# Down products of the experts with tokens on partitions, routing weights applied by VectorE in the sum into the stream

## The chip, the core and the metric

The kernel runs on one core of a Trainium2 chip. The metric is the device time of one launch in microseconds (us). In the text PE is TensorE's matmul pipe, PEld its weight loads, DVE is VectorE, ACT is ScalarE, POOL is GpSimd and SP the engine that issues the transfers. Each engine works through its own queue in order and waits on semaphores for the others.

## What is computed

Eight transformer-like blocks over 8 sequences of 256 tokens with 128 channels. Four of the blocks are mixtures of experts, and the change touches these alone. The first kind (blocks 2 and 4) has one shared expert and seven routed ones with 352 hidden units:

```python
def _expert(x, wg, wu, wd):
    return jax.nn.silu(x @ wg) * (x @ wu) @ wd
...
shared_out = _expert(x, shared_gate, shared_up, shared_down)
logits = x @ Wr * routing_bias
probs = jax.nn.sigmoid(logits)
scores, idx = jax.lax.top_k(probs, TOPK)
scores = scores / scores.sum(-1, keepdims=True)
...
for e in range(n_exp):
    combined = combined + _expert(xf, routed_gate[e], routed_up[e], routed_down[e]) * weights[:, e:e + 1]
return shared_out + combined.reshape(b, s, d)
```

The second kind (the second halves of blocks 6 and 8) has eight routed experts with 256 hidden units, the two best by a softmax over their scores. In both, the result is added to the residual stream x.

## The kernel before

The stream lies in SBUF as XALL, tokens on partitions, and is worked on in NPAIR = 4 pairs of sequences, 512 tokens (NT = 4 tiles of 128) each. `experts(call)` is called four times: calls 0 and 1 are the first kind, calls 2 and 3 the second. In a call the loops run over pairs p, experts e and chunks of hidden units: nch = 3 chunks (128, 128, 96 units) in the first kind, 2 chunks of 128 in the second. `ge` counts experts over all pairs (32 in a call), `g` counts chunks (96 or 64 in a call), and `u` is the chunk within its pair. The order of every engine's queue is the order in which the code of that engine is written; no scheduler moves anything.

For a chunk g, PE forms gate and up products with hidden units on partitions and the pair's 512 tokens as columns (`hidden(g)`, lines 811 to 813: three products in a split precision for each of the two, six of 512 columns in all). ACT takes the silu of the gate half into `m_sg` (line 914). DVE multiplies this by the routing weight of the expert (line 1002, not for the shared expert) and then by the up half into `m_hid` (line 1005, `gated(g)`). PE then forms the down product (`down(g)`, line 831), two chunks later in its queue: `down(g - 2)` stands behind `hidden(g)`. Its fixed operand is the down matrix, its moving operand the 512 token columns of `m_hid`, in fp32 (two instructions), and all chunks of a pair add up in PSUM bank 5, with channels on partitions.

The routing weights are computed by DVE with tokens on partitions: moments and `apply_norm` for the next pair, then `split_ht`, `scale_logits`, `compare`, `rank` and `routes`, spread over the chunks by the constants AT_STATS to AT_ROUTE. As the hidden units stand on partitions and the tokens along the columns, the weights have to get there: `routes` splits them into a high and a low part (`RWHI`, `RW`, lines 989 to 993), PE transposes these (`turn_routes`, line 796), ACT copies them out (`take_routes`, line 902), and for each weighted expert PE spreads its row over 128 partitions by a product with a selector (`weigh(ge)`, line 822), behind `hidden` of its first chunk.

At the end of a pair ACT copies bank 5 to `m_yT` (lines 921 and 933), PE transposes it back (`turn_output`, line 839), and DVE adds it to XALL (`add_output`, line 1013). In the second kind POOL has added the block's other half (YALL) to XALL before that (line 1067). ACT and POOL also split the next expert's gate and up weights into a high and a low part (`high`, line 880, and line 1061); `hidden` of its first chunk waits for them.

## Time and profile before

| | before |
|---|---|
| median of 3 runs (2277.34 to 2282.05) | 2280.62 us |
| the profiled execution, its own time | 2278.59 us |
| its span, first to last instruction | 2276.7 us |
| PE busy in the span | 1919.4 us (84%) |
| DVE busy | 1542.1 us (68%) |
| ACT busy | 1056.1 us (46%) |
| POOL busy | 385.9 us (17%) |
| TensorE clock granted, mean | 0.86 |

The span is the time that the profiler's rows cover. A row of the order of time gives the start, the duration, the engine, the line, and the output and inputs; a duration of PE contains the latency of the result, so what a product costs in a dense stretch is read from the distance of the starts and not from the duration. Idle time of an engine before a row stands in brackets with the work that ended it. The granted clock is 1.00 at TensorE's higher level (2.4 GHz) and 0.50 at its lower one (1.2 GHz).

### The profile page before, as it was taken

To read this page: it belongs to the slowest core of one execution; us is meant where nothing else is said; L and a number is where in the kernel's file an instruction comes from. 1 tells how busy PE (TensorE), PEld (TensorE's weight loads), DVE (VectorE), ACT (ScalarE), POOL (GpSimd) and SP (SyncE) were. 2 spreads that over 40 slices of the span, in tenths; PEclk is the share of its full clock that TensorE was granted. 3 is DMA by queue.
4 is the path that set the end of the run, shared out by engine and by line. 5 is a ranking of instruction groups with operands and counts; after the bars stand their busy time and mean duration, and the time that the engine had idled before them with its cause. 6 is when DMAs were issued, how large, how long until landed. Compare 5 with 4: busy or idle time off the path is not lost. (4 is left out here: it accounts for less than half of the span.)

```text
span 2276.7 us, 29278 instructions
## 1 busy us (share of the span) xinstructions
PE 1919.4 (84%) x10328; PEld 1143.6 (50%) x10328; DVE 1542.1 (68%) x2906; ACT 1056.1 (46%) x1619; POOL 385.9 (17%) x304
## 2 busy tenths in 40 slices
PE   6699987699987775799979987888787759997999
PEld 4466655466653343456545643444444435654555
DVE  4466654466656997666456648999999956663665
ACT  3334423344422230144434438989898823443443
POOL 1122211122213651200022220000000020001222
PEclk9899997799996787599979996767687559997999
DMA  4000000000001000000000000000000000000000
GB/s 171 0 1 1 1 1 0 0 1 0 1 13 44 0 0 0 1 1 2 1 1 1 1 1 1 1 1 1 1 1 1 1 1 2 1 2 1 5 5 10
DMA packets 5086, 15.78 MB, mean 7 GB/s; under 512 B 208, under 2 KB 4304, under 8 KB 4432
## 3 DMA queue, kind: packets, MB, share of 16 engines
q1 hardware_dynamic: 4944, 13.91, 1.6%
q8 instruction: 86, 1.41, 0.3%
q14 instruction: 56, 0.46, 0.1%
HBM read 12.86 MB, written 1.05 MB: 6 GB/s over the span
## 5 line engine op out<-in xcount | busy, mean ns | idle before, releaser
L914 ACT ACTIVATE SCR<-PS 128x512 f32<-128x512 f32 x320 | 190.9, 597 | 482.6 <-PE PS L813 482.3
L1002 DVE TENSOR_TENSOR SCR<-SCR,PS 128x512 f32<-128x512 f32 (+1 forms) x296 | 203.2, 687 | 279.8 <-ACT SCR L914 266.3
L811 PE MATMUL PS<-ROWS 128*128 128x512 f32 (+1 forms) x640 | 366.7, 573 | 3.3 <-DVE SCR L1005 3.3
L831 PE MATMUL PS<-SCR,W 128*128 128x512 f32 (+1 forms) x640 | 342.9, 618 | 1.6 <-DVE SCR L1005 1.6
L1061 POOL TENSOR_TENSOR ROWS<-W,ROWS 128x704 fp32r<-128x704 f32 (+1 forms) x128 | 192.4, 1503 | 605.6 <-ACT ROWS L880 605.6
L813 PE MATMUL PS<-ROWS 128*128 128x512 f32 (+1 forms) x640 | 258.7, 404 | 0.0
L812 PE MATMUL PS<-ROWS 128*128 128x512 f32 (+1 forms) x640 | 257.6, 402 | 0.0
L1005 DVE TENSOR_TENSOR SCR<-SCR,PS 128x512 f32<-128x512 f32 x320 | 219.5, 686 | 51.5 <-ACT SCR L914 41.4
L487 POOL TENSOR_TENSOR rstd<-var,minus_half 128x2 f32<-128x2 f32 x96 | 66.0, 705 | 1105.6 <-DVE var L470 1105.4
L499 PE MATMUL PS<-SCR 128*32 128x256 f32 (+1 forms) x3072 | 188.7, 374 | 3.9 <-DVE YALL L1869 3.7
L1275 ACT ACTIVATE SCR<-PS 128x768 f32<-128x768 f32 x128 | 103.8, 811 | 147.2 <-PE PS L1178 146.2
L811 PEld LDWEIGHTS PS<-ROWS 128*128 128x128 f32 (+1 forms) x640 | 121.5, 190 | 87.7 <-issue 64.7
L812 PEld LDWEIGHTS PS<-ROWS 128*128 128x128 f32 (+1 forms) x640 | 121.1, 189 | 78.9 <-issue 61.3
L1618 PE MATMUL PS<-W,SCR 128*128 128x128 f32 x384 | 91.1, 362 | 62.0 <-ACT SCR L1781 57.0
L831 PEld LDWEIGHTS PS<-SCR,W 128*128 128x128 f32 (+1 forms) x640 | 112.5, 191 | 55.1 <-issue 31.1
L499 PEld LDWEIGHTS PS<-SCR 128*32 128x32 f32 x3072 | 89.2, 120 | 101.0 <-issue 65.6
L813 PEld LDWEIGHTS PS<-ROWS 128*128 128x128 f32 (+1 forms) x640 | 120.3, 188 | 33.3 <-issue 0.3
L1375 DVE TENSOR_REDUCE M<-PS 128x2 f32<-128x256 f32 (+1 forms) x256 | 128.6, 549 | 12.2 <-PE PS L1148 11.8
L1618 PEld LDWEIGHTS PS<-W,SCR 128*128 128x128 f32 x384 | 60.5, 186 | 99.6 <-issue 89.5
L1573 PE MATMUL PS<-ROWS 32*128 32x128 f32 (+1 forms) x512 | 86.7, 428 | 19.6 <-DVE ROWS L1851 7.6
L1351 DVE SCALAR_TENSOR_TENSOR ROWS<-HIGH,W,PS 128x256 fp32r<-128x256 f32 x128 | 55.8, 477 | 63.8 <-ACT HIGH L1264 62.8
L1118 PE MATMUL PS<-HT,W 128*128 128x256 f32 x256 | 82.3, 452 | 17.2 <-DVE ROWS L1351 14.5
(277 smaller groups left out, 3323.6 us busy)
## 6 DMA issues: line engine op xcount, KB each, us to landing
W<-in_w SPq DMA_DIRECT2D x1, 4418.0 KB, 15.3
W<-in_w SPq DMA_DIRECT2D x1, 3072.0 KB, 9.7
W<-in_w SPq DMA_DIRECT2D x1, 2106.0 KB, 19.7
W<-in_w SPq DMA_DIRECT2D x1, 1484.0 KB, 22.7
XALL<-in_x SPq DMA_DIRECT2D x4, 256.0 KB, 4.7
out<-XALL SPq DMA_DIRECT2D x4, 256.0 KB, 2.3
W<-in_w SPq DMA_DIRECT2D x1, 456.0 KB, 3.6
```

What stands on the lines that cost most here:

```text
L499: last = nc.tensor.matmul(PS[first:first + VTILE, bk, cols], stationary, turned[hh][:, kt * SEQ:SEQ + kt * P], start=(i == 0 and kt == 0), ...
L811: mm(o, m_whi[ge % 2][:, a:a + m], m_hthi_t[p % 2], start=True, stop=False)
L812: mm(o, m_whi[ge % 2][:, a:a + m], m_htlo_t[p % 2], start=False, stop=False)
L813: last = mm(o, m_wlo[ge % 2][:, a:a + m], m_hthi_t[p % 2], start=False, stop=True)
L831: mm(bank(5), w(pre + "_down", u * D, D, rows=m), m_hid[0:m, g % 3, :], start=(u == 0), stop=(u == nu - 1)).then_inc(m_down, 1)
L914: A(m_sg[0:m, g % 3, :], PS[0:m, 1 + g % 2, :], ACT.Silu).then_inc(m_silu, 1)
L1002: then(TT(gate, gate, PS[0:m, 6 + e % 2, :], ALU.mult))
L1005: TT(m_hid[0:m, g % 3, :], gate, PS[0:m, 3 + g % 2, :], ALU.mult).then_inc(m_h, 1)
L1061: nc.gpsimd.tensor_tensor(m_wlo[ge % 2][:, 0:2 * hid], w(pre + "_gu", e * 2 * hid, 2 * hid), m_whi[ge % 2][:, 0:2 * hid].bitcast(F32), ALU ...
L1275: A(f_PT[n % 2], PS[:, 4:6, 0:CAUSAL], ACT.Exp, scale=SCALE_F).then_inc(f_p, 1)
L1375: last = reduce(M[:, 2 * (k % 2) + i, 2 * j:2 * j + 2], PS[:, first:first + 2, i * P:i * P + (i + 1) * P], AX, ALU.max)
L1618: last = nc.tensor.transpose(bank(6, i * P, i * P + P), h_S[(n - 2) % 3][:, hl, i * P:i * P + P], ident)
```

## The change

The two operands of the down product change places. `m_hid` is now the fixed operand, a tile of 128 tokens at a time, and the down matrix (128 columns) moves: four fp32 products of 128 columns for a chunk in place of one of 512. The result has tokens on partitions, in bank 5 for even and bank 6 for odd experts, and only the 2 or 3 chunks of one expert add up there. DVE then adds each expert's result into XALL, tile by tile, with the routing weight as a scalar of each partition (`accumulate(ge)`, a SCALAR_TENSOR_TENSOR; one plain addition for the shared expert). `weigh`, `turn_routes`, `take_routes`, `turn_output`, `add_output`, the copy to `m_yT`, the split of the weights and the first multiplication in `gated` are gone. `accumulate(ge)` stands in DVE's queue behind `gated` of the third chunk after the last one of that expert, and `down` of an expert's first chunk waits until `accumulate` of the expert two before has emptied its bank. POOL's addition of YALL now comes ahead of a pair's first `accumulate`: for pair 0 at ge = 1, for the next pair at e = 5.

```diff
                     def turn(p):
 
-                        if p >= 2:
-                            pe.wait_ge(x_out, p - 1)
+                        if p:
+                            pe.wait_ge(m_scaled, p)
                         transpose_xn(pe, p)
...
                     def down(g):
 
+                        ge, u = g // nch, g % nu
                         pe.wait_ge(m_h, g + 1)
-                        u = g % nu
-                        if u == 0 and g:
-                            pe.wait_ge(m_yt, g // nu)
-                        m = ch[u % nch][1]
-                        mm(bank(5), w(pre + "_down", u * D, D, rows=m), m_hid[0:m, g % 3, :], start=(u == 0), stop=(u == nu - 1)).then_inc(m_down, 1)
-
-                    def turn_output(p):
-
...
+                        if g % nch == 0 and ge >= 2:
+                            pe.wait_ge(m_acc, ge - 1)
+                        m = ch[g % nch][1]
                         for t in range(NT):
-                            last = nc.tensor.transpose(bank(0, t * P, t * P + P), m_yT[:, t * P:t * P + P], ident)
-                        last.then_inc(m_y, 1)
+                            last = mm(bank(5 + ge % 2, t * D, t * D + D), m_hid[0:m, g % 3, t * P:t * P + P], w(pre + "_down", u * D, D, rows=m),
+                                      start=(g % nch == 0 and t == 0), stop=(g % nch == nch - 1), skip_group_check=True)
+                        last.then_inc(m_down, 1)
 
                     turn(0)
                     logits(0)
                     for g in range(NPAIR * nu):
                         p, u = g // nu, g % nu
                         hidden(g)
-                        if g == 1:
-                            turn_routes(0)
-                        if first:
-                            if u % nch == 0 and u // nch >= skip:
-                                weigh(g // nch)
...
                         if g >= 2:
                             down(g - 2)
-                        if p and u == 3:
-                            turn_output(p - 1)
...
-                            if u == AT_ROUTES:
-                                turn_routes(p + 1)
                     down(NPAIR * nu - 2)
                     down(NPAIR * nu - 1)
-                    turn_output(NPAIR - 1)
...
                     def gated(g):
 
-                        p, e, m = g // nu, g // nch % 8, ch[g % nch][1]
-                        gate = m_sg[0:m, g % 3, :]
+                        m = ch[g % nch][1]
                         dve.wait_ge(m_silu, g + 1)
-                        if e >= skip:
-                            dve.wait_ge(m_wb, (8 - skip) * p + e - skip + 1)
-                            then(TT(gate, gate, PS[0:m, 6 + e % 2, :], ALU.mult))
                         if g >= 3:
                             dve.wait_ge(m_down, g - 2)
-                        TT(m_hid[0:m, g % 3, :], gate, PS[0:m, 3 + g % 2, :], ALU.mult).then_inc(m_h, 1)
-
-                    def add_output(p):
-
+                        TT(m_hid[0:m, g % 3, :], m_sg[0:m, g % 3, :], PS[0:m, 3 + g % 2, :], ALU.mult).then_inc(m_h, 1)
+
+                    def accumulate(ge):
+
+                        p, e = ge // 8, ge % 8
                         X = pair(XALL, p)
-                        dve.wait_ge(m_y, p + 1)
-                        if not first:
+                        dve.wait_ge(m_down, (ge + 1) * nch)
+                        if not first and e == 0:
                             dve.wait_ge(m_xy, p + 1)
-                        TT(X, bank(0).rearrange("p (t d) -> p t d", t=NT), X, ALU.add).then_inc(x_out, 1)
+                        if ge:
+                            dve.wait_ge(m_acc, ge)
+                        if e < skip:
+                            last = TT(X, bank(5 + ge % 2).rearrange("p (t d) -> p t d", t=NT), X, ALU.add)
+                        else:
+                            for t in range(NT):
+                                last = STT(X[:, t, :], bank(5 + ge % 2, t * D, t * D + D), shares[:, p % 2, t, e - skip:e - skip + 1], X[:, t, :],
+                                           ALU.mult, ALU.add)
+                        last.then_inc(m_acc, 1)
...
                         if g >= 2 or not first:
                             gated(g)
-                        if p and u == 4:
-                            add_output(p - 1)
+                        if g >= nch + 2 and (g - 2) % nch == 0:
+                            accumulate((g - 2) // nch - 1)
...
-                    add_output(NPAIR - 1)
+                    for ge in range((NPAIR * nu - 3) // nch, 8 * NPAIR):
+                        accumulate(ge)
+                    dve.wait_ge(m_acc, 8 * NPAIR)
...
-                        if e == 5 and not first:
-                            X, Y = pair(XALL, p), pair(YALL, p)
-                            nc.gpsimd.tensor_tensor(X, X, Y, ALU.add).then_inc(m_xy, 1)
+                        if not first:
+                            if ge == 1:
+                                add_stream(0)
+                            if e == 5 and p + 1 < NPAIR:
+                                add_stream(p + 1)
```

PE's queue in the first call, behind the first chunk of expert 2 of pair 0, before:

```order
L813 MATMUL PS<-ROWS 128x512
L822 MATMUL PS<-ROWS,SEL 128x512 [waits m_h,m_wt]
L831 MATMUL PS<-SCR,W 128x512 [waits m_h]
L811 MATMUL PS<-ROWS 128x512 [waits m_h,m_lo]
L812 MATMUL PS<-ROWS 128x512
```

The same place now, where line 795 is the old line 813, line 793 the old 811, and line 806 the down product:

```order
L795 MATMUL PS<-ROWS 128x512
L806 MATMUL PS<-W,SCR 128x128 [waits m_h]
L806 MATMUL PS<-W,SCR 128x128 x3
L793 MATMUL PS<-ROWS 128x512 [waits m_h,m_lo]
L794 MATMUL PS<-ROWS 128x512
```

The spreading product of line 822 is gone, and the one down product has become four of 128 columns with SCR (m_hid) as fixed operand.

DVE's queue in the first call at u = 8 of pair 0 (the third chunk of expert 2, then `apply_norm` for pair 1), before:

```order
L1002 TENSOR_TENSOR SCR<-SCR,PS 96x512 [waits m_wb,m_silu]
L1005 TENSOR_TENSOR SCR<-SCR,PS 96x512 [waits m_down,vec]
L478 TENSOR_SCALAR XN<-XALL,mv,rstd 128x128 [waits rstd_ready]
L478 TENSOR_SCALAR XN<-XALL,mv,rstd 128x128
L1002 TENSOR_TENSOR SCR<-SCR,PS 128x512 [waits m_wb,m_silu]
```

The same place now, with line 933 for the old 1005, line 467 for the old 478, and line 948 for `accumulate`:

```order
L933 TENSOR_TENSOR SCR<-SCR,PS 96x512 [waits m_down,m_silu]
L948 SCALAR_TENSOR_TENSOR XALL<-PS,shares,XALL 128x128 [waits m_acc,m_down]
L948 SCALAR_TENSOR_TENSOR XALL<-PS,shares,XALL 128x128 x3
L467 TENSOR_SCALAR XN<-XALL,mv,rstd 128x128 [waits rstd_ready]
L467 TENSOR_SCALAR XN<-XALL,mv,rstd 128x128
L933 TENSOR_TENSOR SCR<-SCR,PS 128x512 [waits m_down,m_silu]
```

One of the two multiplications of a chunk is gone, and in one chunk of three (in the second kind, one of two) four additions stand between `gated` and the work for the next pair.

## Rows read from the trace of the kernel before

**Rows 1.** First call: length, busy us of PE, PEld, DVE, ACT, POOL; then PEclk, DMA

```profile
78.30:334.30 256.00, 246.56 (x865) 151.10 (x865) 154.89 (x305) 96.17 (x152) 56.68 (x37) 0.98 0.00 1
```

**Rows 2.** PE in order of time, first call: start, duration, engine, line, tiles

```profile
307.75 0.40 PE L812 MATMUL PS<-ROWS 128*128 128x512 f32 x1
...
309.00 0.49 PE L822 MATMUL PS<-ROWS,SEL 16*128 16x512 f32 x1
...
310.62 0.40 PE L812 MATMUL PS<-ROWS 128*128 128x512 f32 x1
...
311.79 1.02 PE L831 MATMUL PS<-SCR,W 96*128 96x512 f32 x2
...
312.89 0.39 PE L812 MATMUL PS<-ROWS 128*96 128x512 f32 x1
```

**Rows 3.** Short fp32 products with changing fixed operand; weight load of line 526 (ns)

```profile
118.57 0.40 PE L812 MATMUL PS<-ROWS 128*128 128x512 f32 x1
...
120.60 0.95 PE L789 MATMUL PS<-W,HT 128*128 128x8 f32 x8
...
121.70 0.39 PE L812 MATMUL PS<-ROWS 128*96 128x512 f32 x1
...
367.50 1.05 PE L526 MATMUL PS<-W,HT 128*128 128x128 f32 x8
...
L526 PEld LDWEIGHTS PS<-W,HT x64: 190/192/337, 17.7 to 386.0; 128*128 128x128 f32 x64
```

**Rows 4.** PE around the transposed routing weights, first and third call

```profile
198.18 0.39 PE L812 MATMUL PS<-ROWS 128*96 128x512 f32 x1
...
201.92 0.39 PE L812 MATMUL PS<-ROWS 128*128 128x512 f32 x1
...
1203.70 0.60 PE L796 MATMUL PS<-W,RW 128*16 128x128 f32 x4 [0.21 <-DVE RW L993]
```

**Rows 5.** Start of the first call, PE and DVE in order of time

```profile
82.74 0.40 PE L813 MATMUL PS<-ROWS 128*128 128x512 f32 x1
...
95.95 0.39 PE L812 MATMUL PS<-ROWS 128*128 128x512 f32 x1
...
87.33 0.19 DVE L988 TENSOR_TENSOR rs<-rs 128x28 f32<-128x28 f32 x1
```

**Rows 6.** Start of the third call, PE, POOL and DVE in order of time

```profile
1165.38 0.77 PE L811 MATMUL PS<-ROWS 128*128 128x512 f32 x1 [1.67 <-DVE SCR L1005]
...
1175.03 0.40 PE L812 MATMUL PS<-ROWS 128*128 128x512 f32 x1
...
1157.40 1.34 POOL L1061 TENSOR_TENSOR ROWS<-W,ROWS 128x512 fp32r<-128x512 f32 x1 [5.82 <-ACT ROWS L880]
...
1157.52 1.30 DVE L972 TENSOR_TENSOR rk<-rs 128x64 f32<-128x64 f32 x1
...
1161.16 0.19 DVE L988 TENSOR_TENSOR rs<-rs 128x32 f32<-128x32 f32 x1
```

**Rows 7.** End of the first call, PE and DVE in order of time

```profile
331.10 1.12 PE L831 MATMUL PS<-SCR,W 96*128 96x512 f32 x2 [0.40 <-DVE SCR L1005]
...
333.60 0.69 DVE L1013 TENSOR_TENSOR XALL<-PS,XALL 128x512 f32<-128x512 f32 x1 [2.56 <-PE PS L839]
```

**Rows 8.** DVE in order of time: an addition by tiles, and moments

```profile
57.60 1.13 DVE L716 SCALAR_TENSOR_TENSOR XALL<-PS,small,XALL 128x128 f32<-128x128 f32 x4 [5.50 <-PE PS L589]
...
1170.43 0.86 DVE L458 BATCH_NORM_STATS2 stats<-YALL 128x6 f32<-128x128 f32 x4
...
1171.49 0.29 DVE L470 TENSOR_SCALAR var<-mv 128x2 f32<-128x2 f32 x2
```

**Rows 9.** Third call, dense stretch: POOL, DVE and PEld in order of time

```profile
1313.02 1.29 POOL L1061 TENSOR_TENSOR ROWS<-W,ROWS 128x512 fp32r<-128x512 f32 x1 [4.24 <-ACT ROWS L880]
...
1313.18 0.69 DVE L1005 TENSOR_TENSOR SCR<-SCR,PS 128x512 f32<-128x512 f32 x1
...
1314.92 0.19 PEld L811 LDWEIGHTS PS<-ROWS 128*128 128x128 f32 x1 [0.24 <-issue]
```

More of the change, by code:

```diff
@@ L378, in build @@
         m_whi, m_wlo = ([rows_flat[:, 4 * TOK + (2 * i + k) * 2 * HID0:4 * TOK + (2 * i + k + 1) * 2 * HID0] for i in range(2)] for k in range(2))
-        m_wT = [rows_flat[0:16, (4 + k) * TOK + 8 * HID0:(5 + k) * TOK + 8 * HID0] for k in range(2)]
         RUN = SEQ + 1
@@ L790, in logits @@
                         last.then_inc(m_logits, 1)
-                    def turn_routes(p):
-                        pe.wait_ge(m_rw, p + 1)
-                        for t in range(NT):
-                            last = nc.tensor.transpose(PS[0:16, 0, t * P:t * P + P], RW[:, t, :], ident)
-                        last.then_inc(m_rwt, 1)
                     def hidden(g):
@@ L846, in _ @@
                         hidden(g)
-                        if g == 1:
-                            turn_routes(0)
-                        if first:
-                            if u % nch == 0 and u // nch >= skip:
-                                weigh(g // nch)
-                        elif g >= 2 and u % nch == 0:
-                            weigh(g // nch)
-                        elif g == 1:
-                            weigh(0)
                         if g >= 2:
                             down(g - 2)
-                        if p and u == 3:
-                            turn_output(p - 1)
                         if p + 1 < NPAIR:
@@ L914, in _ @@
                         A(m_sg[0:m, g % 3, :], PS[0:m, 1 + g % 2, :], ACT.Silu).then_inc(m_silu, 1)
-                        if g == 1:
-                            take_routes(0)
-                        if p and u == 1:
-                            act.wait_ge(m_down, p * nu)
-                            if p >= 2:
-                                act.wait_ge(m_y, p - 1)
-                            A(m_yT, bank(5), ACT.Identity).then_inc(m_yt, 1)
                         if u % nch == 0 and 1 <= g // nch < 8 * NPAIR - 1:
@@ L928, in _ @@
                                 probabilities(p + 1)
-                            if u == AT_ROUTES:
-                                take_routes(p + 1)
-                    act.wait_ge(m_down, NPAIR * nu)
-                    act.wait_ge(m_y, NPAIR - 1)
-                    A(m_yT, bank(5), ACT.Identity).then_inc(m_yt, 1)
                 @block.vector
@@ L1055, in _, with add_stream @@
                     inverse_deviation(pool, 0)
+                    def add_stream(p):
+                        X = pair(XALL, p)
+                        nc.gpsimd.tensor_tensor(X, X, pair(YALL, p), ALU.add).then_inc(m_xy, 1)
                     for ge in range(8 * NPAIR):
```

41 lines of the change are left out of this document (7 added, 34 removed).

## Prediction

> **What bounds the kernel now.** I read the busy time by stage first. The experts run in four calls, and the first shows their kind: PE is busy in 246.6 of the 256.0 us at a granted clock of 0.98, DVE in 154.9, ACT in 96.2 [rows 1]. So in these stages PE is the bound, and only what leaves PE's queue, or what PE waits for, can bring time. The other stages are not touched by the diff, and I leave them as they are.
>
> Next I read PE in order of time in a dense stretch. From one L812 to the same one of the next chunk it takes 2.27 us where the chunk has no `weigh` (310.62 to 312.89), and 2.87 us where it has one (307.75 to 310.62) [rows 2]. Inside a plain chunk five steps lie between 310.62 and the down product at 311.79, 0.234 us each, and from there to the next L812 it is 1.10 us, so the old down product takes 1.10 - 0.23 = 0.87 us [rows 2]. PE waits for nobody in these chunks. The waits stand at the start of a call, at `turn_routes` and at the end.
>
> **The spreading products go.** A `weigh` costs 2.87 - 2.27 = 0.60 us [rows 2], far above one step of 0.234, as the change of shape leaves gaps around it. The code has 28 of them in a call of the first kind and 32 in one of the second. One and two of these fall into the starts, which I count below as a whole. 27 x 0.60 = 16.2 us and 30 x 0.60 = 18.0 us a call.
>
> **The down product changes shape.** It has the same columns in all (4 x 128 for 512), but eight weight loads in place of two. What eight short fp32 instructions cost that each bring a new fixed operand is shown twice. The router's product (L789) is of this kind, with only 8 columns, and stands in the same dense stretch: the chunk with it takes 121.70 - 118.57 = 3.13 us, 0.86 more than a plain one. The value product L526 has the very shape of the new one (128x128 fixed, 128 columns): eight in 1.05 us with the latency of the last [rows 3]. Four short transposes take 0.60 us with that latency [rows 4], so four more products are 0.45 us, 0.1125 each. The router's are 0.86 / 8 = 0.107. So the new product is 0.86 to 0.90 us, and I take the middle, 0.88, since the two rows differ by less than their reading: 0.01 us more than before in each chunk, 96 x 0.01 = 1.0 us and 64 x 0.01 = 0.6 us a call, lost, and a plain chunk is 2.28. The weight load itself lasts 0.19 us in that row [rows 3], longer than the 0.11 between two starts, so in these rows one load runs beside the products before it.
>
> The Trainium skill speaks against the change here. "TensorE: Matmul & The Clock Gate" says under "The mechanism" that a weight load overlaps with running matmuls only where they lie in different row groups, and under "LDWEIGHTS (loading the stationary operand)" that the load takes its columns divided by 1.2 in ns, so an estimate of 107 ns for 128 columns. Both operands fill all rows here; by the rule a pair would be 0.107 + 0.107 us, a down product 1.71 us, and the kernel some 265 us longer than my sum. The trace does not agree with that rule where the shape is the same: 0.11 us a pair [rows 3].
>
> **The transposes go.** In calls of the first kind a chunk with `turn_routes` takes 201.92 - 198.18 = 3.74 us [rows 4], 1.47 above a plain one, as PE waits for DVE's RW. Three in a call (the fourth is in the start): 4.4 us. In the second kind the row shows an idle time of 0.21 us ahead of it [rows 4], and four short transposes at 0.107: 0.64 us, three times, 1.9 us. `turn_output` is four such transposes with no wait: 0.43 us, three times inside a call, 1.3 us. What `turn` still waits for at u = 5 of the second kind (DVE's normed tiles) stays: `gated` gets shorter there, `accumulate` comes in ahead of it.
>
> **The start of a call.** In the first kind PE stops behind `hidden(1)`, whose last product starts at 82.74, as `turn_routes(0)` waits for the routing; `hidden(4)` has its first L812 at 95.95 [rows 5]. Now `hidden(2)`, `down(0)`, `hidden(3)` and `down(1)` follow at once, to 82.74 + 0.23 + 2 x 2.28 = 87.53. `hidden(4)` needs `gated(2)`, which stands in DVE's queue behind `routes(0)`. That ends with L988 at 87.52 [rows 5]; with 0.69 for the product and 0.15 for the two handovers PE goes on at 88.4. Against 95.95 - 0.23 = 95.7 that is 7.3 us, with one `weigh` in it. In the second kind even `gated(0)` stands behind `routes(0)`. L988 ends there at 1161.35 [rows 6]. POOL's addition of YALL, for pair 0, now falls into the ranking behind L1061, which ends at 1158.74. Such an operation of POOL is not free for DVE: L972 took 1.30 us while L1061 ran, and ended with it [rows 6]. So I put the chain back by up to 1.29 us (the addition taken like POOL's operation of [rows 9]), and `hidden(2)` starts at about 1163.4 in place of 1165.38. What follows ran at the lower clock level until about `hidden(4)`, whose L812 is at 1175.03 [rows 6]. If the clock stays up, that L812 comes at 1163.4 + 2 x 2.28 + 0.23 = 1168.2, 6.8 us earlier; if the slow stretch stays as it is, only the 1.9 us and two spreading products at 0.60 are won, 3.1. The new idle time, from about 1161 to 1163.4, lies between cases that I see, so I take the middle, 5.0, and keep both ends.
>
> **The end of a call.** From the last down product at 331.10 to the end of L1013 at 334.29 it is 3.19 us [rows 7]: product, copy, transposes, addition. Now the product starts about 0.70 earlier, as one multiplication is gone, its result is there at 331.53 (0.88 and 0.25 of latency), and four additions of L716's form take 1.13 us [rows 8]: 332.7, 1.6 us earlier.
>
> **What DVE gets, and what hides it.** It loses one product of 0.72 us with its handover in nearly each chunk and gets 1.13 us for each expert, which is less. But it comes in a lump, and behind it in DVE's queue wait `gated` of the next chunk and through it PE's `hidden` two chunks on. Today `gated` ends at 1313.18 + 0.69 = 1313.87, and the load for the `hidden` that needs it comes at 1314.92, 1.05 us later [rows 9]. The removed product adds 0.72 to that, the removed `weigh` takes 0.60: 1.17. The worst chunk is that with the moments of the next pair: 0.72 + 1.13 + 1.35 (from 1170.43 to the end of L470 [rows 8]) is 3.20 against a chunk of 2.28, so the next `gated` is 0.92 late, inside 1.17. The next chunk has only 0.72, and the lateness is gone. So I cost it at nothing; without that cover it would be at most 1 us in 24 lumps of this sort (three pairs of each call, moments and routes), 24 us. POOL does not hold these additions as it held L972, as long as they behave like L1005, which reads PSUM and took its usual 0.69 beside L1061 [rows 9].
>
> The next thing to be late is POOL's split of the next expert's weights in the second kind: it ends at 1314.31, 0.61 us before the load that uses it [rows 9], and the 0.60 of `weigh` leaves that interval. I expect the two to meet without a wait; if it is 0.1 to 0.2 us late in each of 64 experts, 6 to 13 us are lost.
>
> **The sum.** First kind: 7.3 + 16.2 + 4.4 + 1.3 + 1.6 - 1.0 = 29.8 us a call. Second kind: 5.0 + 18.0 + 1.9 + 1.3 + 1.6 - 0.6 = 27.2. Two calls of each: 114.0 us. The profiled execution itself took 2278.6 us, so 2164.6. The median of the runs lies 2.0 us above that execution; I say 2167.
>
> **Rivals.** (a) The eight loads are hidden inside the down product but not at its border: the last short product, 0.107 us, does not cover the 0.19 us load of the next long one. That is 0.08 us in 320 chunks, 27 us: 2194. Against it: behind the router's eight the next chunk begins with no such gap, 0.86 us in all [rows 3]. (b) Slower: the loads are not hidden at all in this place, and a pair takes its load's 0.19 us [rows 3]. The down product is then 8 x 0.19 = 1.52 us, 0.64 above my 0.88, and 320 of them add 205 us: 2372. It decides from 114.0 / 320 = 0.36 us a product, that is from a pair of about 0.155 us. For it: the loads now read what DVE has just written, and their wait for `gated` stands ahead of the first; against it both rows of 0.107 and 0.1125. The rule of the Trainium skill named above ("TensorE: Matmul & The Clock Gate", "The mechanism") is this rival's, and the trace does not agree with it. (c) `accumulate` comes onto the path, as PE's `down` waits for a free bank or `gated` for DVE: 1.13 us for each of 128 experts is 145 us, 2312, slower too. It decides where DVE is later than the 1.17 us worked out above in each expert; the lumps without moments come to 0.72 + 1.13 = 1.85 of 2.28 us and speak against it.
>
> **Chances and range.** The forecast 0.79 (within it the clock at the two starts, -4 to +4 us, the lumps and POOL's split, up to +25), (a) 0.14, (b) 0.04, (c) 0.03. Low end: both starts of the second kind at the full clock, 3.6 us, and all products at 0.86, 6.4 us, come to 2157, and 2155 for the reading of the rows. High end: (a) with some of the lumps, 2203. A measurement of this kernel can tell about 0.2% (5 us) from no change; the forecast and (a) are both faster by more: 0.92. Within 0.2%: 0.01, for a mixture of (a) and (c). Slower: 0.07.
>
> **What would show it.** Right: chunks of the dense stretch all at about 2.28 us between the successors of L812, the four products of `down` in 0.88 us, no idle time of PE ahead of `hidden(2)` in the first kind, DVE's additions at 0.26 to 0.28 us each, the other stages unchanged. Wrong: weight loads with idle time before them inside `down` (b), chunks of 2.35 us and more (a), PE released by DVE's additions or by POOL's split in many chunks (c).

## The result and the profile after

| | before | after |
|---|---|---|
| median | 2281.19 us (2277.34 to 2282.05) | 2161.73 us (2159.34 to 2165.44) |
| the profiled execution | 2278.59 us | 2163.03 us |
| its span | 2276.7 us | 2161.1 us |
| PE busy | 1919.4 us (84%) | 1822.0 us (84%) |
| DVE busy | 1542.1 us | 1454.7 us |
| first call, first product to last addition | 256.0 us | 227.0 us |
| third call | 189.8 us | 160.7 us |

The changed kernel takes 0.9481 of the time before, 95% interval 0.9462 to 0.9499: 119.5 us less, where 114.0 were forecast. The four calls give the whole of it. Here are the view of busy time by stage for the first and the third call after (columns as in [rows 1]; both stretches end 0.05 us or a little more behind the last addition), and four groups of the page (count, busy us, mean ns, idle time of the engine before them):

```profile
79.61:306.70 227.09, 225.20 (x1381) 195.15 (x1381) 126.53 (x321) 91.03 (x144) 58.26 (x37) 0.99 0.00 1
1095.51:1256.30 160.79, 155.66 (x933) 136.53 (x933) 102.11 (x309) 68.33 (x112) 48.89 (x41) 0.97 0.00 1
```

```profile
L806 PE MATMUL PS<-W,SCR 128*128 128x128 f32 (+1 forms) x2560 | 336.7, 275 | 0.0
L793 PE MATMUL PS<-ROWS 128*128 128x512 f32 (+1 forms) x640 | 281.3, 439 | 6.3 <-DVE SCR L933 6.2
L948 DVE SCALAR_TENSOR_TENSOR XALL<-PS,shares,XALL 128x128 f32<-128x128 f32 x480 | 134.3, 341 | 1.3 <-PE PS L806 1.3
L933 DVE TENSOR_TENSOR SCR<-SCR,PS 128x512 f32<-128x512 f32 x320 | 219.3, 686 | 307.6 <-ACT SCR L863 301.4
```

The calls became shorter by 29.0, 29.0, 29.1 and 29.4 us, 116.5 in all; the span by 115.6. PE is still the bound: busy in 225.2 of 227.1 us in the first call, and in 96.8% of the third. `hidden` (L793 to L795) waits for DVE in only 6.2 us of the launch, and `down` (L806) never. DVE waits for the down products only at the ends of the calls.

A plain chunk in PE's order of time, first call (start, duration, engine, line, tiles):

```profile
218.57 0.39 PE L794 MATMUL PS<-ROWS 128*96 128x512 f32 x1
...
219.73 1.05 PE L806 MATMUL PS<-W,SCR 128*128 128x128 f32 x8
220.54 0.48 PE L793 MATMUL PS<-ROWS 128*128 128x512 f32 x1
220.85 0.40 PE L794 MATMUL PS<-ROWS 128*128 128x512 f32 x1
```

From L794 to L794 it is 2.28 us, against 2.27 for the plain and 2.87 for the weighed chunk of [rows 2]. The eight short products take 0.81 us to the next start, and the next L793 needs 0.31 to its successor where the other steps need 0.23: 0.89 us in all. The median chunk is 2.29 us in the first kind and 2.27 in the second; a chunk without a spreading product took 2.25 to 2.27 and 2.24 to 2.25 before.

The end of the first call, PE and DVE in order of time, the counterpart of [rows 7]: the last addition ends at 306.65, 4.00 us after the group of 24 products began that holds the last three chunks.

```profile
302.65 2.84 PE L806 MATMUL PS<-W,SCR 128*128 128x128 f32 x24
...
305.53 1.12 DVE L948 SCALAR_TENSOR_TENSOR XALL<-PS,shares,XALL 128x128 f32<-128x128 f32 x4 [0.33 <-PE PS L806]
```

The starts, counterparts of [rows 5] and [rows 6]. In the first call PE waits 0.68 us ahead of `hidden(4)` (first fence). In the third, PE stops ahead of `hidden(2)`; the rows are PE, then POOL and DVE, then the view by stretches of the same place. The last fence is the same stop in the fourth call, PE and then the stretch behind it:

```profile
89.73 0.47 PE L793 MATMUL PS<-ROWS 128*128 128x512 f32 x1 [0.68 <-DVE SCR L933]
```

```profile
1103.11 0.47 PE L793 MATMUL PS<-ROWS 128*128 128x512 f32 x1 [2.14 <-DVE SCR L933]
...
1104.85 1.91 PE L806 MATMUL PS<-W,SCR 128*128 128x128 f32 x8
...
1109.58 0.39 PE L794 MATMUL PS<-ROWS 128*128 128x512 f32 x1
```

```profile
1097.19 1.34 POOL L1006 TENSOR_TENSOR ROWS<-W,ROWS 128x512 fp32r<-128x512 f32 x1 [5.82 <-ACT ROWS L834]
1098.49 1.28 POOL L999 TENSOR_TENSOR XALL<-XALL,YALL 128x512 f32<-128x512 f32 x1
...
1097.18 0.22 DVE L908 TENSOR_TENSOR rk<-rs 128x64 f32<-128x64 f32 x1
1097.32 1.30 DVE L909 TENSOR_TENSOR rk<-rs 128x64 f32<-128x64 f32 x1
1098.54 1.32 DVE L908 TENSOR_TENSOR rk<-rs 128x64 f32<-128x64 f32 x1
...
1102.28 1.29 DVE L933 TENSOR_TENSOR SCR<-SCR,PS 128x512 f32<-128x512 f32 x2
```

```profile
1101.00:1103.10 2.10, 0.00 (x0) 0.02 (x1) 1.93 (x7) 0.60 (x1) 0.00 (x0) 1.00 0.00 0
1103.10:1104.80 1.70, 1.69 (x6) 1.37 (x7) 0.47 (x1) 0.00 (x0) 0.00 (x0) 0.84 0.00 0
1104.80:1106.90 2.10, 2.10 (x10) 2.04 (x9) 1.19 (x4) 1.12 (x2) 0.62 (x1) 0.50 0.00 0
```

```profile
2005.39 0.77 PE L793 MATMUL PS<-ROWS 128*128 128x512 f32 x1 [2.66 <-DVE SCR L933]
...
2005.39:2008.50 3.11, 3.11 (x8) 2.53 (x9) 0.45 (x1) 0.17 (x1) 0.00 (x0) 0.50 0.03 5
```

Two comparisons of DVE take 1.30 and 1.32 us instead of 0.22, one beside each of POOL's two operations, so the routing ends late. And the granted clock (the third figure from the right) stood at 1.00 in the idle time, and fell to 0.50 when PE had run again for about 1.2 us (at 0.84 over 1.70 us, a third of that stretch is at 0.50): the down products take 1.91 us in place of 1.05. In the fourth call PE is idle for 2.66 us, and the clock is at 0.50 from the restart on. Up to `hidden(4)` both calls take the same 13.5 us.

### The profile page after: what moved, and what is told of

Its sections match the earlier page's. It is cut to its first block and busy times, and to the rows that moved or that the text cites. A ratio compares the mean times of both kernels' runs of the same rounds, so it can differ in the third digit from the quotient of the medians.

```text
span 2161.1 us, 32508 instructions
## 1 busy us (share of the span) xinstructions
PE 1822.0 (84%) x12000; PEld 1283.9 (59%) x12000; DVE 1454.7 (67%) x3033; ACT 1035.1 (48%) x1587; POOL 387.3 (18%) x303
## 3 DMA queue, kind: packets, MB, share of 16 engines
q8 instruction: 99, 1.62, 0.3%
HBM read 12.86 MB, written 1.05 MB: 6 GB/s over the span
## 5 line engine op out<-in xcount | busy, mean ns | idle before, releaser
L933 DVE TENSOR_TENSOR SCR<-SCR,PS 128x512 f32<-128x512 f32 x320 | 219.3, 686 | 307.6 <-ACT SCR L863 301.4
L806 PEld LDWEIGHTS PS<-W,SCR 128*128 128x128 f32 (+1 forms) x2560 | 335.2, 192 | 28.0
L806 PE MATMUL PS<-W,SCR 128*128 128x128 f32 (+1 forms) x2560 | 336.7, 275 | 0.0
L793 PE MATMUL PS<-ROWS 128*128 128x512 f32 (+1 forms) x640 | 281.3, 439 | 6.3 <-DVE SCR L933 6.2
L1006 POOL TENSOR_TENSOR ROWS<-W,ROWS 128x704 fp32r<-128x704 f32 (+1 forms) x128 | 194.3, 1518 | 502.2 <-ACT ROWS L834 502.2
L795 PE MATMUL PS<-ROWS 128*128 128x512 f32 (+1 forms) x640 | 255.3, 399 | 0.0
L794 PE MATMUL PS<-ROWS 128*128 128x512 f32 (+1 forms) x640 | 255.0, 398 | 0.0
L795 PEld LDWEIGHTS PS<-ROWS 128*128 128x128 f32 (+1 forms) x640 | 119.0, 186 | 31.3
L793 PEld LDWEIGHTS PS<-ROWS 128*128 128x128 f32 (+1 forms) x640 | 120.7, 189 | 25.3 <-issue 8.7
L948 DVE SCALAR_TENSOR_TENSOR XALL<-PS,shares,XALL 128x128 f32<-128x128 f32 x480 | 134.3, 341 | 1.3 <-PE PS L806 1.3
L794 PEld LDWEIGHTS PS<-ROWS 128*128 128x128 f32 (+1 forms) x640 | 120.4, 188 | 16.7
## 6 DMA issues: line engine op xcount, KB each, us to landing
XALL<-in_x SPq DMA_DIRECT2D x4, 256.0 KB, 5.5
out<-XALL SPq DMA_DIRECT2D x4, 256.0 KB, 2.3
```

The costliest lines, as they stand in the source:

```text
L793: mm(o, m_whi[ge % 2][:, a:a + m], m_hthi_t[p % 2], start=True, stop=False)
L794: mm(o, m_whi[ge % 2][:, a:a + m], m_htlo_t[p % 2], start=False, stop=False)
L795: last = mm(o, m_wlo[ge % 2][:, a:a + m], m_hthi_t[p % 2], start=False, stop=True)
L806: last = mm(bank(5 + ge % 2, t * D, t * D + D), m_hid[0:m, g % 3, t * P:t * P + P], w(pre + "_down", u * D, D, rows=m), start=(g % nch == ...
L933: TT(m_hid[0:m, g % 3, :], m_sg[0:m, g % 3, :], PS[0:m, 3 + g % 2, :], ALU.mult).then_inc(m_h, 1)
L948: last = STT(X[:, t, :], bank(5 + ge % 2, t * D, t * D + D), shares[:, p % 2, t, e - skip:e - skip + 1], X[:, t, :], ALU.mult, ALU.add)
```

## The experiments

The kernel before ran beside each set: 2281.31 us (the first four kernels), 2284.69 (the next four) and 2282.56 (the last two). Ratios are against these. Where a few us matter between sets, I go by the calls of the two traces: the sum of all chunks of a call, from the first L794 (before: L812) of its first chunk to that of its last. What lies outside the calls varies from 1380 to 1388 us over the twelve traces. After the change these sums are 221.33, 221.26, 155.00 and 154.94 us; before they were 248.78, 248.81, 182.59 and 182.9.

**1. The spreading products put back into the kernel after** (into a bank that nobody reads).

```diff
...
                         hidden(g)
+                        if u % nch == 0 and u // nch >= skip:
+                            e = u // nch
+                            mm(bank(7), SEL[0:16, e - skip:e - skip + 1].broadcast_to([16, P]), m_hthi_t[p % 2][0:16, :], start=True, stop=True)
```

> The changed kernel with one spreading product put back on PE for each weighted expert, at its old place behind the first chunk's hidden product, in the old shape (16 rows, 512 columns, one fixed column spread over 128). It reads 16 rows of the normed tokens and writes bank 7, which nobody reads; DVE and ACT do nothing more than in the changed kernel. Theory (PE's queue is the bound, a spreading product costs 0.60 us): 120 x 0.60 = 72 us more than the changed kernel, about 2234. Rival (DVE's second multiplication was what the time went into, PE's product came along with it): no change, about 2162.

Measured: 2239.73 us (2236.41 to 2242.0), ratio 0.9812 (0.9788 to 0.9835), 78.0 us more than after. The calls' sums rise by 17, 17, 21 and 21 us. A chunk with the product takes 2.91 us in the first kind and mostly 2.89 to 2.90 in the second, against 2.29 and 2.27: 0.62 us each in the dense stretch. Over 120 products it is 0.65 us each, as the starts of the second kind, with two products in each, became 2.6 to 2.8 us longer. So this is the largest part of the gain, and PE pays it, not DVE.

**2. The kernel before without DVE's second multiplication.**

```diff
                             dve.wait_ge(m_wb, (8 - skip) * p + e - skip + 1)
-                            then(TT(gate, gate, PS[0:m, 6 + e % 2, :], ALU.mult))
```

> The kernel before without the multiplication by the routing weight on DVE (line 1002), so the weights are not applied; all of PE's, ACT's and POOL's work stays. Theory (PE is the bound): only places where DVE is on the path gain, four starts and four ends at 0.7 us and six waits of PE for normed tiles in calls three and four at up to 0.7 us: 5 to 10 us less than before, 2271 to 2276. Rival (DVE's load is what mattered): the 296 multiplications of 0.69 us go with the time, some 100 us less, about 2180.

Measured: 2260.1 us (2256.64 to 2262.3), ratio 0.9904 (0.9883 to 0.9925), 21 us less than before: more than my theory said, and far from the 100 of the rival. Plain chunks stay at 2.27 us. What shrinks are the few places where PE waits for DVE. The start of a call of the second kind, up to `hidden(4)`, falls from 18.74 to 15.16 us; the clock is back at its higher level one chunk earlier there (the fourth chunk takes 2.25 us for 3.80). The chunk with `turn_routes` in the first kind falls from 3.74 to 2.76 us, the one with `turn` in the second from 4.37 to 3.65. These make 7.2, 5.9 and 4.3 us; the theory had 0.7 for a start and nothing for `turn_routes`. PE at `turn`, in order of time, in the kernel before, in this one, and after the change (second line of each pair of transposes):

```profile
1181.59 0.58 PE L450 MATMUL PS<-W,XN 128*128 128x128 f32 x2 [1.31 <-DVE XN L478]
```

```profile
1170.59 0.58 PE L450 MATMUL PS<-W,XN 128*128 128x128 f32 x2 [0.59 <-DVE XN L478]
```

```profile
1114.84 0.58 PE L439 MATMUL PS<-W,XN 128*128 128x128 f32 x2 [0.56 <-DVE XN L467]
```

The multiplication alone takes 0.72 us out of that wait, and the kernel after has almost the same 0.56 us. So it is one multiplication less in DVE's queue that shortens it. The additions of `accumulate`, which stand ahead of it in the kernel after, add nothing: they end at 1113.28, before the silu that the next multiplication needs (1113.81).

```profile
1112.16 1.12 DVE L948 SCALAR_TENSOR_TENSOR XALL<-PS,shares,XALL 128x128 f32<-128x128 f32 x4
...
1113.21 0.60 ACT L863 ACTIVATE SCR<-PS 128x512 f32<-128x512 f32 x1 [1.16 <-PE PS L795]
```

**3. The kernel before without the spreading products**, DVE still multiplying twice (by the up half in place of the weight).

```diff
-                        if first:
-                            if u % nch == 0 and u // nch >= skip:
-                                weigh(g // nch)
-                        elif g >= 2 and u % nch == 0:
-                            weigh(g // nch)
-                        elif g == 1:
-                            weigh(0)
...
-                            dve.wait_ge(m_wb, (8 - skip) * p + e - skip + 1)
-                            then(TT(gate, gate, PS[0:m, 6 + e % 2, :], ALU.mult))
+                            then(TT(gate, gate, PS[0:m, 3 + g % 2, :], ALU.mult))
```

> The kernel before without the 120 spreading products on PE; the multiplication on DVE stays and takes the up half from PSUM in place of the spread weights (so the weights are not applied), and the routing's transposes stay. Theory: 120 x 0.60 = 72 us less than before and a little more at the starts of calls three and four, where PE waits for ACT's copy before the first one: 2203 to 2210. Rival (DVE): no change, about 2281.

Measured: 2221.7 us (2220.01 to 2222.2), ratio 0.9736 (0.9718 to 0.9753), 59.6 us less than before, some 12 to 18 short of what I expected. Plain chunks are at 2.25, as expected. But now DVE comes too late. The group of the first `hidden` product by what ended the idle time before it, and a row of the third call in order of time:

```profile
  DVE SCR L997: 10.8, 20
```

```profile
1170.25 0.60 PE L796 MATMUL PS<-W,RW 128*16 128x128 f32 x4 [1.15 <-DVE RW L986]
```

DVE makes PE wait 10.8 us in 20 places ahead of `hidden`; after the change it is 6.2 in four. At `turn_routes` of the second kind PE now waits 1.15 us where [rows 4] has 0.21, and in the first kind 1.5 for 0.89. The spreading products had covered DVE's second multiplication. Removing either alone wins 21 or 60 us; putting the products back into the changed kernel costs 78. So the two removals belong together.

**4. The kernel after with the down product's old shape.**

```diff
-                        for t in range(NT):
-                            last = mm(bank(5 + ge % 2, t * D, t * D + D), m_hid[0:m, g % 3, t * P:t * P + P], w(pre + "_down", u * D, D, rows=m),
-                                      start=(g % nch == 0 and t == 0), stop=(g % nch == nch - 1), skip_group_check=True)
+                        last = mm(bank(5 + ge % 2), w(pre + "_down", u * D, D, rows=m), m_hid[0:m, g % 3, :], start=(g % nch == 0), stop=(g % nch == nch - 1))
```

> The changed kernel with the old operands of the down product: the down matrix is fixed and 512 token columns move, one product a chunk in place of four; banks, waits and the additions are those of the changed kernel, which adds channels to tokens (the result lies transposed). Theory (eight weight loads are hidden, a product costs 0.88 against 0.87 us, and the changed kernel's plain chunks of 2.27 to 2.28 against 2.25 before say 0.02 us): 3 to 8 us less than the changed kernel, 2154 to 2159. Rival (exposed loads are still being paid somewhere in the changed kernel): 30 us and more less, under 2132.

Measured: 2156.42 us (2153.95 to 2159.01), ratio 0.9451 (0.9432 to 0.947), 5.3 us less than after. The calls' sums fall by 7.0 us together, 0.022 us for each of 320 products, and the median chunk goes back to 2.25 and 2.24. So the new shape costs a little, as expected.

**5. The additions into the stream made twice.**

```diff
+                        for again in range(2):
+                            if again:
+                                then(last)
+                            if e < skip:
...
+                                for t in range(NT):
+                                    last = STT(X[:, t, :], bank(5 + ge % 2, t * D, t * D + D), shares[:, p % 2, t, e - skip:e - skip + 1], X[:, t, :],
+                                               ALU.mult, ALU.add)
                         last.then_inc(m_acc, 1)
```

> The changed kernel with every addition of an expert's result made twice (so the result counts twice), 2.3 us in place of 1.13 on DVE for each expert. DVE's mean load in the second kind is then 2 x 0.72 + 2.3 = 3.7 us in two chunks of 4.54. Theory (1.17 us of lateness are covered): the chunk with the addition leaves the next multiplication 0.72 + 2.3 - 2.28 = 0.7 late, covered; the lumps with moments, ranking and routes are 1.5 to 2.1 late, 0.3 to 1 us over, some 24 to 36 times, and the four ends wait 1.2 each: 15 to 45 us more than the changed kernel, 2177 to 2207. Rival (the additions are on the path): 128 x 1.17 = 150 us more, about 2312.

Measured: 2196.73 us (2195.14 to 2203.84), ratio 0.9622 (0.9597 to 0.9646), 35 us more than after. Most chunks stay at 2.27 to 2.29 us; the extra time sits in lumps, where DVE has the next pair's moments, norm or routing to do as well, and at the ends. There the chunk with `turn` takes 4.42 to 4.68 us for 3.64, and `down` waits for a bank once in a while (the group of the additions: who waited for them, us, times):

```profile
  PE PS L806: 2.7, 8
```

By the calls of the two traces 28.6 us more lie in the chunks, of which 11 at the norm, 15 at the routing and 1.5 behind the moments, and 9.4 more at the four ends. All 128 additions at 1.13 us on the path would be 145 us. So DVE has room for the additions once but not twice.

**6. The down products made twice** (again into a bank that nobody reads).

```diff
+                        for t in range(NT):
+                            last = mm(bank(7, t * D, t * D + D), m_hid[0:m, g % 3, t * P:t * P + P], w(pre + "_down", u * D, D, rows=m),
+                                      start=(t == 0), stop=True, skip_group_check=True)
                         last.then_inc(m_down, 1)
```

> The changed kernel with the four down products of each chunk made a second time, into bank 7, which nobody reads. Measures the price of the four products by itself. Theory (a pair of load and product costs 0.11 us, loads hidden): 320 x 0.88 to 0.90 = 282 to 288 us more than the changed kernel, 2443 to 2450, less what the longer chunks hide of other waits. Rival (a load's 0.19 us a pair): 320 x 1.52 = 486 us more, about 2648; the rule that a load waits for the product before it: 320 x 1.71 = 547 more, about 2709.

Measured: 2438.21 us (2432.86 to 2440.64), ratio 1.0669 (1.0643 to 1.0695), 276.5 us more than after, 0.864 for each of 320 product groups. PE in order of time:

```profile
150.80 1.05 PE L806 MATMUL PS<-W,SCR 96*128 96x128 f32 x8
151.69 1.06 PE L809 MATMUL PS<-W,SCR 96*128 96x128 f32 x8
```

From one group of eight to the next it is 0.89 us, 0.11 a product. The group costs what the router's and the value product's rows said [rows 3]; the few us that are missing are waits that the longer chunks now hide.

**7. The order at the start of a call.** Both kinds rank first, then gate chunks 0 and 1, then finish the routes; POOL's addition of pair 0 comes one expert later.

```diff
-                    if first:
-                        gated(0)
-                        gated(1)
                     compare(0, range(NT))
                     rank(0)
+                    gated(0)
+                    gated(1)
                     routes(0)
...
-                        if g >= 2 or not first:
+                        if g >= 2:
                             gated(g)
...
-                            if ge == 1:
+                            if ge == 2:
                                 add_stream(0)
```

> The changed kernel with another order at the start of each call: DVE ranks first, then makes the first two multiplications, and then only the last four steps of the routing; POOL's addition of the block's other half for pair 0 comes one expert later, away from the ranking. Theory: in the second kind PE's 2.14 us of idle time ahead of the third chunk and the fall of the clock behind it go, so the fifth chunk comes at 4.5 instead of 8.3 us behind the end of the second, 3.8 us in each of two calls; in the first kind 0.68 us each. Together 9 us, about 2153. Rival (the clock falls at the resumption whatever stood before, or the routing is late for the first addition): under 4 us, 2158 and more.

Measured: 2150.08 us (2149.1 to 2150.21), ratio 0.9411 (0.9391 to 0.9432), 11.6 us less than after. The calls' sums fall by 0.4, 0.4, 3.6 and 3.6 us, 8.0 in all; the rest lies outside the calls, where nothing was edited, and is not due to this order.

**8. The same with `turn` and what follows one chunk later in the second kind.**

```diff
-                AT_STATS, AT_APPLY, AT_TURN, AT_SPLIT, AT_LOGITS, AT_PROBS, AT_ROUTE = 2, 4, 5, 6, 7, 8, 9
+                AT_STATS, AT_APPLY, AT_TURN, AT_SPLIT, AT_LOGITS, AT_PROBS, AT_ROUTE = 2, 4, 6, 7, 8, 9, 10
```

> The kernel of e7_start_order, and in the second kind the work for the next pair from the transposes on is one chunk later (constants 6, 7, 8, 9, 10 for 5, 6, 7, 8, 9). Theory: PE's wait for the normed tiles goes, some 0.9 us in each of six pairs, 5.6 us, and the probabilities with their two table loads of 1.28 us fall into a chunk in which ACT has no weights to split, so the 0.26 us behind them go too, 1.6 us: 7 us less than e7_start_order, about 2146. Rival (the wait only moves, as ACT or DVE is late one chunk later): within 2 us of e7_start_order.

Measured: 2151.81 us (2147.0 to 2154.45), ratio 0.9417 (0.9393 to 0.9441): no difference from the kernel before it. `turn` falls from 3.65 to 2.71 us, and the chunk at u = 11 rises from 2.27 to 3.09. The rows there, ACT, POOL and PE in order of time:

```profile
1124.54 1.28 ACT L851 ACT_TABLE_LOAD   x1
...
1126.09 1.28 ACT L863 ACT_TABLE_LOAD   x1
...
1127.87 0.62 ACT L834 ACTIVATE ROWS<-W 128x512 fp32r<-128x512 f32 x1
...
1128.57 1.27 POOL L1005 TENSOR_TENSOR ROWS<-W,ROWS 128x512 fp32r<-128x512 f32 x1 [4.10 <-ACT ROWS L834]
...
1129.89 0.50 PE L793 MATMUL PS<-ROWS 128*128 128x512 f32 x1 [0.55 <-POOL ROWS L1005]
```

ACT changes its table for the probabilities (L851) and back just where it should split the next expert's weights. The split, POOL's half of it and then PE come late. Most of the wait only moved: the second kind's sums fall by 1.1 and 0.7 us, where the theory had 3.5 a call.

**9. The same with the probabilities yet another chunk later**, behind that split.

```diff
-                AT_STATS, AT_APPLY, AT_TURN, AT_SPLIT, AT_LOGITS, AT_PROBS, AT_ROUTE = 2, 4, 6, 7, 8, 9, 10
+                AT_STATS, AT_APPLY, AT_TURN, AT_SPLIT, AT_LOGITS, AT_PROBS, AT_ROUTE = 2, 4, 6, 7, 8, 10, 11
```

> The kernel of e8_start_and_turn with the probabilities of the second kind yet one chunk later (constants 6, 7, 8, 10, 11), so that ACT's two table loads stand behind its split of the next expert's weights and not ahead of it. Theory (in e8_start_and_turn the wait for the normed tiles went, 0.94 us in each of six pairs, and 0.56 us came back as PE waited for POOL's split, late behind the table loads): PE's wait for POOL goes, the 0.26 us behind the table loads are back; the second kind's calls are 2 to 3 us shorter than in e7_start_order each, so 4 to 6 us less than that kernel. Rival (something else is late by as much in that chunk): the calls stay as in e8_start_and_turn.

Measured: 2145.72 us (2145.34 to 2147.73), ratio 0.941 (0.9397 to 0.9422), 4.4 us less than number 7, 16.0 less than after. The second kind's sums are 148.77 and 148.79 us, 2.6 under those of number 7. PE at `turn`, then at the chunk behind the probabilities:

```profile
1111.27 0.60 PE L439 MATMUL PS<-W,XN 128*128 128x128 f32 x4
...
1125.40 1.05 PE L806 MATMUL PS<-W,SCR 128*128 128x128 f32 x8
1126.47 0.47 PE L793 MATMUL PS<-ROWS 128*128 128x512 f32 x1
```

`turn` waits for nobody now (chunk 2.70 us). Behind the probabilities 0.26 us remain, as 1125.40 to 1126.47 is 1.07 for 0.81. This is the fastest kernel of the study. Against the two before it by ratio the lead is within the intervals; it rests on the sums of the calls, where the move shows.

**10. POOL's addition alone one expert later**, else the kernel after.

```diff
-                            if ge == 1:
+                            if ge == 2:
                                 add_stream(0)
```

> The changed kernel with one edit of e7_start_order alone: POOL's addition of the block's other half for pair 0 comes one expert later, out of DVE's ranking. Theory (in the changed kernel L908 takes 1.32 us there beside that addition in place of 0.22): the ranking ends 1.1 to 1.3 us earlier, PE's idle time ahead of the third chunk is 0.9 to 1.0 us in place of 2.14, and so much is won in each of the two calls, 2 to 2.6 us, and up to 2 us more in each if the clock then doesn't fall. Rival (DVE's long instruction is the ranking's own): idle time of 2.1 us as before.

Measured: 2154.55 us (2154.39 to 2157.11), ratio 0.9449 (0.9436 to 0.9462), 7.2 us less than after. The second kind's sums fall by 2.63 and 2.61 us; the rest is again outside. POOL, DVE and PE in order of time, then the view by stretches:

```profile
1098.85 1.34 POOL L1006 TENSOR_TENSOR ROWS<-W,ROWS 128x512 fp32r<-128x512 f32 x1 [5.82 <-ACT ROWS L834]
...
1098.97 1.31 DVE L909 TENSOR_TENSOR rk<-rs 128x64 f32<-128x64 f32 x1
1100.20 0.21 DVE L908 TENSOR_TENSOR rk<-rs 128x64 f32<-128x64 f32 x1
...
1103.68 0.47 PE L793 MATMUL PS<-ROWS 128*128 128x512 f32 x1 [1.09 <-DVE SCR L933]
```

```profile
1100.29:1103.98 3.69, 2.60 (x7) 1.62 (x6) 3.42 (x11) 1.01 (x2) 0.00 (x0) 0.71 0.00 0
1103.98:1106.20 2.22, 2.22 (x15) 1.99 (x14) 0.38 (x2) 0.86 (x2) 0.00 (x0) 1.00 0.00 0
```

One of the two long comparisons is gone (0.21 us), PE's idle time is 1.09 us in place of 2.14, and the clock stays at 1.00 afterwards. Of the 2.6 us, 1.05 are the shorter wait and some 1.6 the clock's fall that does not come: after the change the two chunks behind the idle time took 3.56 and 2.60, 1.62 more than two plain ones. The comparison that runs beside POOL's L1006 is as long as before.

## Why the prediction held, and where it did not

**What bounds the kernel.** PE, as read from [rows 1] and [rows 2]. Number 1 shows it for the spreading products. That what DVE got instead is covered is seen in the waits after the change and in number 5.

**The spreading products, 0.60 us each.** In number 1 a product costs 0.62 us in the dense stretch of either kind. From before to after, a chunk that had one fell from 2.87 to 2.28 us and from 2.86 to 2.27: 0.59, which is the forecast's 0.60 less 0.01 for the down product. Two small misses cancel in it, 0.62 for 0.60 and 0.02 for 0.01. This term, 68.4 of the 114.0 us, was right. What it silently needed was that DVE loses its second multiplication in the same change: number 3 without that wins only 59.6.

**The down product, 0.88 us.** It is 0.89, and the loss is 0.022 us a product (number 4) for my 0.01: 7.0 us in place of 3.2. The weight loads are hidden, as this line of the view by lines says (ns, minimum, median, maximum) beside 0.10 to 0.11 us from product to product:

```profile
L806 PEld LDWEIGHTS PS<-W,SCR x2560: 187/192/333, 85.5 to 2156.9; 128*128 128x128 f32 x157, 96*128 96x128 f32 x40
```

So rival (b), 2372 us, falls. Of the Trainium skill the prediction quoted from "TensorE: Matmul & The Clock Gate", "The mechanism", that a load overlaps only where row groups differ; these pairs fill all rows and overlap all the same, 0.19 us of load beside 0.10 to 0.11 from start to start. The same section names a second way, that the load goes into a background weight buffer ahead of running products; the overlap in the trace agrees with that. The prediction had quoted half of what the page says.

**Rival (a), the border.** Here the argument was wrong in a detail and the number right. I wrote that behind the router's eight products there is no gap at the border. There is one, in the trace of before (PE in order of time; the next L812 stands at 121.70 in [rows 3]):

```profile
121.41 0.46 PE L811 MATMUL PS<-ROWS 128*96 128x512 f32 x1
```

It is 0.29 us to the next start instead of 0.23, and in the kernel after 0.31: the 0.08 us that (a) had computed. But my 0.86 for the router ran from L812 to L812 and so held that gap already. (a) would have counted it twice, hence not 2194.

**The transposes.** The chunks that had `turn_routes` in the first kind are plain now: 3.74 - 2.26 = 1.48 us, three in a call, 4.4 as forecast. In the second kind this term was too small: the chunk fell from 3.05 us (once 3.28) to 2.27, so 0.78 or more for 0.64: 1.2 us more than forecast over six chunks. The forecast had read PE's wait there from the idle time in brackets, 0.21 us, which begins only behind the latency of the product before; the distance of the chunks' starts, used in the first kind, holds all of it. `turn_output` is gone with no trace of a new wait.

**What `turn` waits for "stays": this step failed.** I had set the shorter DVE queue (`gated`) against the new `accumulate` and put the sum at nothing. The wait in the second kind went from 1.31 to 0.56 us, the chunk from 4.37 to 3.64, six times: 4.4 us more than forecast. Number 2 gives the same fall by the missing multiplication alone, and the additions end before the silu and so add nothing. Against it stands a small wait that I had not seen: at u = 10 of the second kind a chunk of 2.53 us, 0.26 over a plain one, 1.6 us in six. Before, the chunk had a spreading product and took 2.86 us, as others with one. ACT, DVE and PE in order of time, third call after the change:

```profile
1123.44 1.28 ACT L851 ACT_TABLE_LOAD   x1
...
1124.98 1.28 ACT L863 ACT_TABLE_LOAD   x1
1126.28 1.19 ACT L863 ACTIVATE SCR<-PS 128x512 f32<-128x512 f32 x2
...
1126.90 0.69 DVE L933 TENSOR_TENSOR SCR<-SCR,PS 128x512 f32<-128x512 f32 x1 [2.24 <-ACT SCR L863]
...
1127.74 0.47 PE L793 MATMUL PS<-ROWS 128*128 128x512 f32 x1
```

ACT's two table loads hold the silu, so `gated(9)` and then `hidden(11)` come late.

**The starts.** First kind: `hidden(4)` comes 9.85 us after the first L794, against 17.07 before: 7.2 us won for 7.3. Second kind: 13.5 against 18.74, 5.2 won for 5.0. In the second, both halves of the guess occurred: POOL's addition held the ranking by 1.1 us, and the clock fell for part of the way. The 5.0 was the middle between 3.1 and 6.8 and not worked out, so that it came this close is luck. Number 10 takes the addition away, and number 7 most of the rest; these two show that the remaining wait was the ranking and its place in the queue.

**The end.** 1.5 us won (calls less their chunk sums) for 1.6.

**What DVE gets.** The additions are hidden in the dense stretch: `down` never waits, and `hidden` only at the starts and, behind ACT's table loads, at u = 10. Number 5 bounds the room: twice the work costs 35 us and not 145. So rival (c), 2312 us, falls, but the room is small. The forecast named the chunk with the moments as the worst; twice the work cost 1.5 us there, and 26 at the norm and the routing. The cover was larger than its 1.17 us, too. In the dense stretch after the change the multiplication ends at 1123.63, and the load for the `hidden` that needs it comes 1.54 us later (DVE and PEld in order of time):

```profile
1122.94 0.69 DVE L933 TENSOR_TENSOR SCR<-SCR,PS 128x512 f32<-128x512 f32 x1 [1.49 <-ACT SCR L863]
...
1125.17 0.19 PEld L793 LDWEIGHTS PS<-ROWS 128*128 128x128 f32 x1
```

The difference fits the new down product, which holds back the next `hidden` by 0.81 us (219.73 to 220.54) where the old one took 0.46 (311.79 to 312.25 before); no run tests this alone. POOL's split, for which I saw a margin of about zero, makes nobody wait after the change; in number 8, behind ACT's table loads, PE waited 0.55 us for it.

**The sum.** Of the 5.5 us between 114.0 and 119.5, the calls give 2.5 (116.5 for 114.0). Chunk by chunk against before, `turn` gave 4.4 us more than forecast, `turn_routes` of the second kind 1.2, its starts 0.6, and small ones 0.4. Against these stand 2.1 at the chunks that never had a spreading product (0.023 us lost in each for 0.01), 1.6 at u = 10 and 0.4 at the ends. Outside the calls 0.9 us were lost. The remaining 3.9 is how the medians stand to the profiled executions: the one before ran 2.6 us under its median, the one after 1.3 over it.

## What to carry to other kernels

Price an operation by the distance of starts between two chunks with and without it, over the whole chunk, borders included: a 16-row product cost 0.60 to 0.62 us here where a step of the same columns took 0.23, and eight short fp32 products cost 0.86 to 0.90 in each place measured. Where an operation is taken from the bounding engine, ask which engine's lateness it had covered; here the full gain came only because the same change took a multiplication from VectorE. For a step moved to an engine with room, add up the worst lump and not the mean, and double the step once to see how much room is left.

## What was not expected of the hardware

In the third call TensorE's granted clock did not fall in the idle time of 2.14 us but about 1.2 us after PE had resumed. In the fourth, behind 2.66 us, it fell as PE resumed, and behind an idle time of 1.09 us it did not fall (number 10). So the stop of the third call, which looks like 2 us, cost 3.8 with the 1.6 that the lower level took behind it.

VectorE's comparisons, SBUF to SBUF, took 1.30 to 1.32 us for 0.22 in the rows above, where they ran beside one of POOL's operations on SBUF, and ended with it. The products of L933 and the additions of L948, which read one operand from PSUM, kept to 673 to 690 ns and 335 to 351 ns in the whole launch. The Trainium skill says this of two SBUF inputs beside a GpSimd operation in "SBUF — State Buffer", "Who interferes with whom": the second to issue is blocked until the first is through; the trace agrees, with 1.31 beside 1.34 us.
